# Keys and queries of the first two tiles by halves of the contraction, their weights fetched as half tiles around the second piece of x

### What does this kernel compute?

```python
q = (x @ WQ_w + WQ_b).reshape(Bx, Lx, nh, d)      # x: (4, 1024, 512), 16 heads of 64
k = (x @ WK_w + WK_b).reshape(Bx, Lx, nh, d)
ak = (ax @ WK_w + WK_b).reshape(Bx, 1, nh, d)     # ax: the condition, one row for each sequence
av = (ax @ WV_w + WV_b).reshape(Bx, 1, nh, d)
pad_k = jnp.pad(k, ((0, 0), (1, 1), (0, 0), (0, 0)))
k_shift = jnp.stack([pad_k[:, t:Lx + t] for t in range(3)], axis=3)
K = concatenate([ak broadcast, k_shift], axis=3)  # four keys for each token
V = concatenate([av broadcast, k_shift], axis=3)  # the values of the window are its keys
alphas = softmax(einsum('blhd,blhjd->blhj', q, K) / sqrt(d), axis=-1)
att = einsum('blhj,blhjd->blhd', alphas, V).reshape(Bx, Lx, nh * d)
return x + att @ WO_w + WO_b
```

### What was edited?

Weight tiles 0 to 3 in order of use (keys and queries of tiles 0 and 1) are fetched as two halves by columns, each half covering two contraction steps: four first halves ahead of the second piece of x, four second halves behind it. Their high and low parts are made by halves too. VectorE now makes the low parts of the queries of tiles 0 and 1 (before, of tile 0 only), GpSimd those of the keys and of all later weights. TensorE runs the first two contraction steps of both tiles, then the last two of both. The small transfer of `collect` is issued behind query tile 2 instead of 1.

```diff
+FIRST = 4
-DVE_LOW = [("q", 0)]
-POOL_LOW = [i for i in SPLIT if i not in DVE_LOW]
+DVE_LOW = [(("q", c), part) for part in range(2) for c in range(FIRST // 2)]
+POOL_LOW = [(("k", c), part) for part in range(2) for c in range(FIRST // 2)] + [(i, None) for i in SPLIT[FIRST:]]
+HIGH = [(i, part) for part in range(2) for i in SPLIT[:FIRST]] + [(i, None) for i in SPLIT[FIRST:]]
+PART_COLS = {0: slice(0, C // 2), 1: slice(C // 2, C), None: slice(0, C)}
...
         def _(sp):
+            def load_half(item, part):
+                n, cols = ORDER[item], PART_COLS[part]
+                sp.dma_start(raw_slot(item)[:, cols], wts[item[0]][item[1]][:, cols]).then_inc(half_in[n][part], 16)
+
-            load(("k", 0))
+            load_half(("k", 0), 0)
             load_x(0, 0)
-            load(("q", 0))
+            for item in ITEMS[1:FIRST]:
+                load_half(item, 0)
             load_x(0, 1)
+            for item in ITEMS[:FIRST]:
+                load_half(item, 1)
             sp.dma_start(biases[:], biases_in).then_inc(small_in, 16)
-            for item in ITEMS[2:]:
+            for item in ITEMS[FIRST:]:
                 load(item)
...
         def _(pe):
             keys_of(0, 0, first)
             warm_up(WARM_BETWEEN)
             queries_of(0, 0, first)
+            keys_of(0, 1, first)
+            queries_of(0, 1, first)
             warm_up(WARM_BETWEEN)
             keys_of(0, 0, second)
             queries_of(0, 0, second)
-            for c in range(1, NC):
+            keys_of(0, 1, second)
+            queries_of(0, 1, second)
+            for c in range(FIRST // 2, NC):
                 keys_of(0, c)
...
         def _(act):
-            def weight_high(item):
-                w, c = item
-                act.wait_ge(*raw_arrived(item))
-                act.activation(w_hi[w][:, c, :], raw_slot(item), ACT.Copy).then_inc(w_hi_ready, 1)
+            def weight_high(item, part=None):
+                (w, c), cols = item, PART_COLS[part]
+                act.wait_ge(*raw_arrived(item, part))
+                act.activation(w_hi[w][:, c, cols], raw_slot(item)[:, cols], ACT.Copy).then_inc(w_hi_ready, 1)
...
-            weight_high(("k", 0))
-            ahead = iter(SPLIT[1:])
+            weight_high(("k", 0), 0)
             x_high(0, 0)
             x_high(0, 1)
-            weight_high(next(ahead))
+            for item in SPLIT[1:FIRST]:
+                weight_high(item, 0)
             x_high(0, 2)
             x_high(0, 3)
-            for _ in range(2):
-                weight_high(next(ahead))
+            for item in SPLIT[:FIRST]:
+                weight_high(item, 1)
+            ahead = iter(SPLIT[FIRST:])
             for c in range(NC):
                 keys_out(0, c)
...
         def _(dve):
             x_low(0, 0)
             x_low(0, 1)
-            weight_low(next(lows))
+            for _ in range(FIRST // 2):
+                weight_low(*next(lows))
             x_low(0, 2)
             x_low(0, 3)
+            for _ in range(FIRST // 2):
+                weight_low(*next(lows))
```

More of the change, by code:

```diff
@@ L165, in build @@
         raw_in = [sem(f"raw_in{s}") for s in range(RING)]
+        half_in = [[sem(f"half_in{n}{part}") for part in range(2)] for n in range(FIRST)]
         x_in = [[sem(f"x_in{h}{n}") for n in range(2)] for h in range(2)]
@@ L214, in value_summed, with last_part, high_done, low_done @@
             return pool_value_ready, POOL_SUMS.index((h, c)) + 1
[L216 to L220, removed]
+        def last_part(item):
+            return 1 if ORDER[item] < FIRST else None
+        def high_done(item, part=None):
+            return w_hi_ready, HIGH.index((item, part)) + 1
+        def low_done(item, part=None):
+            if (item, part) in POOL_LOW:
+                return w_low_pool, POOL_LOW.index((item, part)) + 1
+            return w_low_dve, DVE_LOW.index((item, part)) + 1
         def raw_slot(item):
@@ L224, in raw_slot, with raw_arrived @@
             return raw[:, n % RING, :]
-        def raw_arrived(item):
+        def raw_arrived(item, part=None):
             n = ORDER[item]
-            return raw_in[n % RING], 16 * (n // RING + 1)
+            if n < FIRST:
+                return half_in[n][part], 16
+            return raw_in[n % RING], 16 * (n // RING + (n % RING >= FIRST))
         def window(c, h):
@@ L253, in load @@
                     else:
-                        sp.wait_ge(*low_done(before))
+                        sp.wait_ge(*low_done(before, last_part(before)))
                 sp.dma_start(raw_slot(item), wts[item[0]][item[1]]).then_inc(raw_in[n % RING], 16)
@@ L270, in _ @@
                     load_x(1, 1)
-                if item == ("q", 1):
+                if item == ("q", 2):
                     sp.dma_start(collect[:], collect_in).then_inc(collect_in_sb, 16)
@@ L312, in keys_of @@
                 before = []
-                if h == 0 and ks[0] == 0:
-                    pe.wait_ge(w_hi_ready, SPLIT.index(("k", c)) + 1)
-                    before.append(((1, 0, 0), *low_done(("k", c))))
+                if h == 0:
+                    part = None if len(ks) == KC else 2 * ks[0] // KC
+                    pe.wait_ge(*high_done(("k", c), part))
+                    before.append(((1, 0, ks[0]), *low_done(("k", c), part)))
                 if n == 0:
@@ L328, in queries_of @@
                 before = []
-                if h == 0 and ks[0] == 0:
-                    pe.wait_ge(w_hi_ready, SPLIT.index(("q", c)) + 1)
-                    before.append(((1, 0, 0), *low_done(("q", c))))
+                if h == 0:
+                    part = None if len(ks) == KC else 2 * ks[0] // KC
+                    pe.wait_ge(*high_done(("q", c), part))
+                    before.append(((1, 0, ks[0]), *low_done(("q", c), part)))
                 if n >= 2:
@@ L367, in output_of @@
                 if h == 0 and t == 0:
-                    pe.wait_ge(w_hi_ready, SPLIT.index(("o", c)) + 1)
+                    pe.wait_ge(*high_done(("o", c)))
                     pe.wait_ge(*low_done(("o", c)))
@@ L519, in step, with weight_low @@
                 return steps[0]
[L521 to L524, removed]
+            def weight_low(item, part):
+                (w, c), cols = item, PART_COLS[part]
+                dve.wait_ge(*high_done(item, part))
+                dve.tensor_tensor(w_lo[w][:, c, cols], raw_slot(item)[:, cols], w_hi[w][:, c, cols].bitcast(F32),
                                   ALU.subtract).then_inc(w_low_dve, 1)
@@ L669, in _, with weight_low @@
         def _(pool):
[L670 to L673, removed]
+            def weight_low(item, part):
+                (w, c), cols = item, PART_COLS[part]
+                pool.wait_ge(*high_done(item, part))
+                pool.tensor_tensor(w_lo[w][:, c, cols], raw_slot(item)[:, cols], w_hi[w][:, c, cols].bitcast(F32),
                                    ALU.subtract).then_inc(w_low_pool, 1)
@@ L705, in _ @@
                 add_value(h, c)
-                for item in lows:
-                    weight_low(item)
+                for item, part in lows:
+                    weight_low(item, part)
                     break
```

### Where does the old version spend its time?

How to read it: one execution, slowest core, us unless ns; L and a number is a source line. 1 busy time by engine, 2 the same in 40 slices (tenths; PEclk the granted TensorE clock), 3 DMA queues, 4 the chain that set the end, 5 groups by cost and what they waited for, 6 DMA issues and landing times.

```text
span 91.9 us, 1659 instructions; the slowest of 8 cores (90.5 to 91.9 us)
## 1 busy us (share of the span) xinstructions
PE 85.2 (93%) x638; PEld 73.7 (80%) x638; DVE 60.7 (66%) x97; ACT 34.9 (38%) x83; POOL 53.9 (59%) x58
## 2 busy tenths in 40 slices
PE   5999679999999999999999999999999996999950
PEld 4777569998899997799999799978688863877830
DVE  1045024144044999979985988998674989998860
ACT  6235198655719350049635212332410032224100
POOL 0040089999975500008789999999920597896000
PEclk9999999999999999999999999999999999999999
DMA  1789999599999996987781200000029910000146
GB/s 34 213 210 227 294 339 192 177 168 237 274 279 324 286 194 169 252 257 242 160 185 47 78 0 7 0 0 0 0 39 178 206 33 11 0 0 0 64 172 220
DMA packets 7592, 13.25 MB, mean 144 GB/s; under 512 B 1056, under 2 KB 1312, under 8 KB 7584
## 3 DMA queue, kind: packets, MB, share of 16 engines
q1 hardware_dynamic: 7056, 12.10, 49.7%
q0 software_dynamic: 528, 1.05, 6.6%
HBM read 12.10 MB, written 1.05 MB: 143 GB/s over the span
## 4 chain that ended last, share of the span: by engine, by line
PE 72%; DMA 9%; DVE 8%; POOL 3%; SPq 2%; ACT 1%; issue 1%; DVEq 1%; POOLq 0%
PE ps_q L294 24%; PE ps_k L294 21%; DMA raw<-in_wk 9%; PE ps_o L349 6%; PE ps_k L376 4%; PE ps_k L372 3%; PE ps_k L373 3%; PE ps_o L372 2%; DVE value_terms_apart L550 2%; PE ps_o L376 2%; PE ps_o L373 2%; DVE raw L570 2%; DVE wk_lo L562 2%; POOL wk_lo L673 1%; DVE x_raw L541 1%; DVE x_raw L550 1%
## 5 line engine op out<-in xcount | busy, mean ns | idle before, releaser
L673 POOL TENSOR_TENSOR wk_lo<-raw,wk_hi 128x512 fp32r<-128x512 f32 x8 | 10.3, 1293 | 11.7 <-ACT wk_hi L436 11.7
L673 POOL TENSOR_TENSOR wo_lo<-raw,wo_hi 128x512 fp32r<-128x512 f32 x8 | 10.6, 1341 | 10.6 <-ACT wo_hi L436 10.6
L680 POOL TENSOR_TENSOR pair_value<-value_terms_apart 128x256 f32<-128x256 f32 x12 | 9.6, 802 | 5.6 <-DVE value_terms_apart L550 5.5
L550 DVE SCALAR_TENSOR_TENSOR value_terms_apart<-keys,key_to_value,ps_s 128x768 f32<-128x768 f32 x12 | 11.9, 1004 | 1.3 <-PE ps_s L362 1.3
L294 PE MATMUL ps_k<-x_hi,wk_hi 128*128 128x258 f32 (+1 forms) x64 | 10.9, 291 | 1.2 <-ACT wk_hi L436 1.2
L460 ACT ACTIVATE keys<-ps_k,neg_cond_key 128x257 f32<-128x257 f32 (+1 forms) x16 | 7.6, 476 | 11.1 <-PE ps_k L294 11.0
L541 DVE SCALAR_TENSOR_TENSOR score_terms_apart<-ps_q,biases,keys 128x768 f32<-128x768 f32 x8 | 8.1, 1012 | 5.0 <-PE ps_q L294 5.0
L294 PE MATMUL ps_k<-x_lo,wk_hi 128*128 128x258 f32 (+1 forms) x64 | 11.0, 291 | 0.0
L294 PE MATMUL ps_q<-x_hi,wq_hi 128*128 128x256 f32 x64 | 10.9, 290 | 0.0
L294 PE MATMUL ps_k<-x_hi,wk_lo 128*128 128x258 f32 (+1 forms) x64 | 10.6, 286 | 0.1
L294 PEld LDWEIGHTS ps_k<-x_hi,wk_hi 128*128 128x128 f32 x64 | 9.1, 192 | 1.9 <-ACT wk_hi L436 1.4
(11 more groups left out here) (75 smaller groups left out, 156.7 us busy)
## 6 DMA issues: line engine op xcount, KB each, us to landing
raw<-in_wk SPq DMA_DIRECT2D x8, 256.0 KB, 6.8
raw<-in_wq SPq DMA_DIRECT2D x8, 256.0 KB, 6.7
raw<-in_wv SPq DMA_DIRECT2D x8, 256.0 KB, 7.0
raw<-in_wo SPq DMA_DIRECT2D x8, 256.0 KB, 5.3
x_raw<-in_xT SPq DMA_DIRECT2D x4, 258.0 KB, 6.1
raw<-in_x SPq DMA_DIRECT2D x4, 256.0 KB, 3.4
raw<-in_bo POOLq DMA_DIRECT2D x1, 1024.0 KB, 9.2
out<-raw SPq DMA_DIRECT2D x3, 256.0 KB, 2.1
```

What stands on the lines that cost most here:

```text
L550: dve.scalar_tensor_tensor(value_term[n % V_SLOTS], window(c, h), key_to_value[:, c:c + 1], alpha, ALU.add, ALU.mult).then_inc(value_term_ ...
L673: pool.tensor_tensor(w_lo[w][:, c, :], raw_slot(item), w_hi[w][:, c, :].bitcast(F32), ALU.subtract).then_inc(w_low_pool, 1)
L680: pool.tensor_tensor(pair_value[:, n % PAIRS, :], own[:, 0, :], own[:, 1, :], ALU.add).then_inc(pair_ready, 1)
```

### How long did it take before?

| what | value |
|---|---|
| time, median of 3 runs | 93.31 us (93.18 to 93.77) |
| the profiled execution's own time | 93.7 us |
| its span on the slowest core, and the range of the cores | 91.9 us, 90.5 to 91.9 us |
| busy share of TensorE's matmuls | 93% |
| VectorE, ScalarE, GpSimd | 66%, 38%, 59% |
| granted clock of TensorE, mean of each core | 0.999 to 1.0 |
| share of the chain that ended last: TensorE, DMA, VectorE | 72%, 9%, 8% |

### Faster or slower?

The kernel now needs 1.2% more time.

The changed kernel takes 94.44 us (median of 4 runs, 94.09 to 94.91) against 93.25 us for the kernel before (93.04 to 93.77): a ratio of 1.0118, 95% interval 1.0065 to 1.0171. It is slower by 1.2 us where 1.2 us were to be gained.

What follows compares the result with a forecast made beforehand. TensorE was taken to bound the kernel nearly everywhere; filling its early hole would start tile 2 near 14.1 instead of 15.4 us, 1.3 us earlier, with 1.2 us reaching the end: 92.1 us, range 91.2 to 93.4 us.

Steps and rivals of the forecast that it cites:

- 1.2 us were to be gained: Whole kernel: tile 2 begins 1.3 us earlier and most of that reaches the end, counted as 1.2 us.
- The bytes queued ahead of the second piece of x stay the same.: Start of the kernel: four half tiles instead of two whole ones stand ahead of that piece, the same bytes.
- the forecast's arrival: Start of the kernel: the second piece of x lands at 9.89 us, 7.78 us after its issue.
- the forecast 11.0: Start of the kernel: after x lands and ScalarE's work, TensorE resumes near 11.0 us, 0.6 us later than before.
- The opposite way named in the prediction: Start: doubled requests land x 1 us later, second halves wait another 1.1 us, 94.1 us; slower by over 1% 0.14.
- The size of the hole.: Start: TensorE, busy 0.76 of 2.00 us from 8 to 10 us, resumes only at 10.39 us after x lands.
- the forecast's sum: From TensorE's return near 11.0 us, 2.9 us of half items plus 0.2 us for GpSimd: tile 2 near 14.1 us.
- ScalarE's high parts of tile 2 just in time.: At tile 2's start, near 14.1 us: ScalarE's high parts of its weights expected just in time for TensorE.
- Most of the gain should reach the end.: After tile 2: later holes depend on work TensorE releases, so 1.2 us of the 1.3 us should remain.

### Why was the prediction wrong?

**Main cause.** The change made the kernel 1.2 us slower (94.44 against 93.25 us) because of how its half tiles lie in HBM: they are half rows of the weight tiles, 1 KB taken out of every 2 KB, and three of the four first halves queued ahead of the second piece of x came in slowly. A 1 KB packet took 105 ns on the average between 5 and 8 us, and by 8 us 0.92 MB were in on the median core instead of 1.29 MB. With the same requests, order and schedule but the halves stored packed in an array of their own, the packets took 61 ns, 1.27 MB were in, and the kernel was level with the one before (93.69 against 93.64 us beside it, ratio 0.9999, 0.9966 to 1.0033). That one difference removes the whole loss.

**"The bytes queued ahead of the second piece of x stay the same."** This step failed. The bytes did stay the same, and the time to fetch them did not: ScalarE starts on that piece at 9.7 us on the median core instead of 8.4, and the second halves come later still. The forecast had kept the arrival of the kernel before. It is not the number of requests that does it: in the kernel before with its first two weight tiles split into halves, as many requests with as many bytes stood ahead of x, the packets took 54 ns, and x was started on at 8.3 us. (That kernel took 95.82 us all the same: its first products came late, and TensorE's clock was then halved on four cores.) The runs show that the layout in HBM decides, the packing or the place in an array of its own, since nothing else was changed. What about it is slow stays open: half rows alone are not, for the second halves in the changed kernel, from 8 us on, took 46 to 50 ns a packet in three of four requests, and the first half of query tile 0 took 60 ns in the kernel before with split tiles, against 141 ns in the change. The Trainium skill, on the page "DMA: Bandwidth & Descriptors", section Specifications, gives 512 B as the smallest transfer for line rate; by that rule rows of 1 KB cost nothing. The traces agree for packed halves at 61 ns, and disagree for the change's first halves at 105 ns.

On the slowest core the forecast's arrival came out all the same, by luck: it had taken 9.89 us from the one core of the kernel before on which the piece landed late, and after the change all cores start on it at 9.4 to 10.2 us. So TensorE's return at 11.14 us, near the forecast 11.0, confirms nothing. From there to key tile 2 the forecast counted 3.1 us: 2.9 us for the products of four half tiles and 0.2 us for a low part. The slowest core took 4.06 us, to 15.20 us, as the second halves and their high and low parts came late.

**The opposite way named in the prediction** (x 1 us later, the second halves trickling in, 94.1 us) is what happened, nearly to the size: x 1.3 us later and 94.44 us. It was put down to doubled requests, which is not the reason, so that the size fits is in part luck; it was given a chance of 0.14.

**The size of the hole.** The forecast let the hole end with the landing of the second piece of x, and read that off one core, core 6, where ScalarE started on the piece at 9.92 us and key tile 2 began at 15.3 us. On the seven others ScalarE started on it at 8.1 to 8.9 us, and on the median core key tile 2 began at 14.6 us. Core 4 was as slow as core 6 (both 91.9 us), and there, as on four others, the chain went by the next key tile: the 9% of DMA in the chain of the profile before are core 4's load of that tile, not the x of core 6. Core 4 of the kernel before, the chain of waits (start us, us, what):

```profile
3.06 8.07 DMA raw<-in_wk
...
11.15 0.64 ACT wk_hi L436
...
11.86 1.30 POOL wk_lo L673
...
13.20 0.75 PE ps_k L294 x4
```

TensorE waits for the whole of key tile 1 to land, and then for its low part. On these five cores the arrival of x did not end the hole; what the forecast's sum would have given for them, no run shows.

**"ScalarE's high parts of tile 2 just in time."** This failed by 0.8 us on the slowest core, 0.31 us ahead of key tile 2 and 0.53 us inside it. The step left out a link: the key copy of tile 0 needs the sign-flipped key bias, and the change put the low parts of two second halves ahead of that flip on VectorE, the last of them waiting for the last half tile. On the slowest core the copy waited 0.83 us; the high and the low part of key tile 2 followed as late, and TensorE lost 0.45 to 0.53 us inside that tile on all eight cores. Issuing the bias's transfer earlier did nothing for it (95.09 us, the flip still at 13.3 to 15.1 us); moving the flip ahead on VectorE as well removed the loss on four of eight cores, where the loads allowed it, and left the time at 94.56 us. With packed halves, the two moves together gave 93.29 us against 93.69 without them, with overlapping intervals (0.9932 to 1.0005 and 0.9966 to 1.0033): a second cost, of the order of 0.3 us and not settled by the times.

**"Most of the gain should reach the end."** Not even an earlier start pays in full. With the halves packed and the flip ahead the first scores are collected at 21.4 us on the median core instead of 21.9, but the end of TensorE's work comes only 0.25 us earlier (87.7 against 88.0 us). From the collection of scores behind the last key tile to the last collection, the kernel before takes 4.1 us on all eight cores; the change takes 4.8 us on six of eight, and with packed halves, with the flip ahead or not, it is 4.8 us on all eight. The last stretch gives some 0.3 us of it back. In that place VectorE starts on the low part of one tile and GpSimd 0.04 to 0.06 us later on the sum of another, and one of the two takes longer. Timelines of the changed kernel, first core 0, then core 5:

```profile
61.95 0.48 DVE L591 SCALAR_TENSOR_TENSOR att_lo<-value,cond_value_biased,att_hi 128x256 fp32r<-128x256 f32 x1
...
62.00 1.03 POOL L719 TENSOR_TENSOR value<-pair_value,value_terms_apart 128x256 f32<-128x256 f32 x1
```

```profile
61.93 1.04 DVE L591 SCALAR_TENSOR_TENSOR att_lo<-value,cond_value_biased,att_hi 128x256 fp32r<-128x256 f32 x1
...
61.97 0.72 POOL L719 TENSOR_TENSOR value<-pair_value,value_terms_apart 128x256 f32<-128x256 f32 x1
```

On core 5 VectorE is the slow one, with 1.04 instead of 0.48 us, and stays so for the tiles behind, and its chain ends last there. In all 56 core traces of this case the stretch takes 4.8 us where this instruction takes 1.04 to 1.06 us, and 4.1 us where it takes 0.48 or 0.49; in the kernel before, GpSimd starts 0.09 to 0.12 us behind it. The Trainium skill, "SBUF — State Buffer", section Who interferes with whom, describes a port pair that VectorE and GpSimd share, the only cause of contention, and calls it an exclusive lock. The two timelines agree in that one of the two instructions takes longer while both run. VectorE starts first in both, so they do not show what decides which one it is, and no run here tested the ports. Why the change brings GpSimd's start closer remains open.

### What carries over to other kernels?

When a tile is to be fetched in parts, look at how the parts lie in HBM: the same bytes in the same number of requests came in at 105 or 61 ns a packet between 5 and 8 us by the layout alone, and here the host, which lays the weights out anyway, could store the parts packed. Before a hole is priced, see what ends it on every core: the time is that of the slowest core, and here two cores were equally slow for different reasons. And when work is added to an in-order engine, follow what stands behind it there: one small instruction (0.16 us here) held a copy that held a tile.

### What did the runs show of the hardware that was not expected?

- 1 KB packets between 5 and 8 us took 105 ns on the average when they were the first halves of rows in three tiles, 61 ns when the same halves were packed, and 54 ns when both halves of a tile were fetched soon behind each other. From 8 us on, the second halves of the same rows took 46 to 50 ns in three of four requests.
- TensorE's granted clock fell to 0.50 on four of eight cores of the kernel before with its first two weight tiles split. On the slowest core TensorE had been idle for 1.92 us between warm-up and the first product and for 0.64 us behind the first two matmuls; the clock was still at 0.50 from 12 to 14 us, and the run took 95.82 us.
- Where a GpSimd addition started 0.04 to 0.05 us behind a VectorE instruction, the VectorE instruction took 1.04 to 1.06 us instead of 0.48; where it started 0.05 to 0.12 us behind, the addition took longer, 0.96 to 1.04 us instead of 0.72 to 0.74. All 56 core traces show one or the other; the stretch up to the last collection of scores takes 0.7 us longer in the first case.
